# A depthwise convolution with gating on one Trainium2 core: TensorE's program without loops, and one evacuation of four on VectorE

## The chip, the core and the metric

The kernel runs on one core of a Trainium2 chip. A core has TensorE (PE; its weight loads are listed apart, as PEld), VectorE (DVE), ScalarE (ACT), GpSimd (POOL) and SyncE (SP), which here issues all the transfers. Each engine works through its own list of instructions and waits for the others through semaphores. The metric is the device time of one execution in microseconds (us).

## What is computed

The input x has 16 images of 64 channels of 256 x 256 floats. Three depthwise convolutions are added up, a gate for each channel is made from the mean of the result, and a 1x1 convolution mixes the channels:

```
xm = _dwconv(x, w7, b7, 3) + _dwconv(x, w5, b5, 2) + _dwconv(x, w3, b3, 1)
y = jnp.mean(xm, axis=(2, 3))
y = jax.nn.relu(y @ fc1_w.T + fc1_b)
y = jax.nn.sigmoid(y @ fc2_w.T + fc2_b)
x_se = xm * y[:, :, None, None]
out = jnp.einsum('nchw,oc->nohw', x_se, w1x1[:, :, 0, 0]) + b1x1[None, :, None, None]
return out + x
```

## The kernel before

The three kernels are summed to one of 7x7. An image is worked in 16 steps (`NQ`), each for a quad of four channels (`NC`). Step q of image n does two things: the convolution of quad q of image n (`conv`), and the mixing of two blocks of rows of image n-1 (`mix`), whose gate is known only when the whole image has been convolved. So there are 16 images of steps with a convolution, the first of them without mixing, and a seventeenth that only mixes.

The convolution is done on TensorE as products with banded weights (`conv_slots`, L565 to L586): 36 slots for each half `h` of the columns, and in each slot one matmul for each of the four channels `c`, into a PSUM bank of that channel; 288 matmuls a step. Weights and data are split in a high and a low part (`whi`, `wlo`, `hi`, `lo`), and three of the products are summed. In image 0 the steps take turns between two sets of four banks (`bank`, L176); in the others the second set belongs to the mixing, so that all steps use the same four conv banks. Slot 0 of a step waits bank by bank until the evacuation of the step before has freed it (`evac_done`, L578). The mixing (`mix_steps`, L588) follows the convolution in each step.

The other engines work around that. SP (L252) loads the residual rows for the mixing, stores what has been added, and loads x and the weight boxes three steps ahead. VectorE in each step (L461) adds bias and residual to the mixed rows of the step before (`add`, L434), transposes the convolved data that this step's mixing reads (`z_in`, L428), and transposes x for the next step (`x_in`, L418). ScalarE (L357) makes `hi`, `whi` and `wlo` for the next step and then evacuates the four banks one by one into Y (`evacuate`, L345): a copy with a sum over the bank (`accum_out`), from which the mean comes. A copy of Y waits until the transposes that read the old contents are through (`tz_done`). GpSimd makes `lo` (L299).

The order of the work is written out by hand; each engine's steps are straight code in all engines but TensorE. TensorE's list (`image`, L642) has the steps 0 and 15 of an image written out (in image 0 the steps 0, 1, 2 and 15), and between them a loop whose body has two steps and whose waits count with registers. Step 0 of a mixed image (`first_step`, L603) has the small matmuls of the gate between its convolution slots: L611 needs the sums of the whole image before, L615, L621 and L626 go on from it, and VectorE computes between them (L485 to L513).

Of the kernel before, what the change touches and what calls it, by code (L numbers as in the profile page):

```python
# [20 lines left out]
def conv_se_kernel(nc, x, w7, b7, w5, b5, w3, b3, fc1_w, fc1_b, fc2_w, fc2_b, w1x1, b1x1, out):  # L21
# [3 lines left out]
    ACT = mybir.ActivationFunctionType  # L25
# [34 lines left out]
    with ctx:  # L60
# [3 lines left out]
        def sem(name):  # L64
            return ctx.enter_context(nc.semaphore(name))
# [84 lines left out]
        left_done = sem("left_done")  # L150
        conv_done = sem("conv_done")
        evac_done = sem("evac_done")

        tz_done = sem("tz_done")
        mix_done = sem("mix_done")
# [15 lines left out]
        def need(eng, s, v):  # L171

            if not isinstance(v, int) or v > 0:
                eng.wait_ge(s, v)

        def bank(c, par, mix):  # L176

            return ps_other[:, c] if par and not mix else ps_conv[:, c]
# [13 lines left out]
        def more(n, q, ahead):  # L192

            return q + ahead < NQ or not (isinstance(n, int) and n == N - 1)

        def middle(tab, size, off):

# [124 lines left out]
        @block_.scalar  # L322
        def _(act):
            def x_hi(t, h):
                act.wait_ge(tin_done, 4 * t + 2 * h + 2)
                if h == 0:
                    need(act, left_done, t)
                else:
                    need(act, conv_done, 4 * t)
                nc.scalar.activation(hi[:, h, :, 0:KW], xT[:, h], ACT.Copy).then_inc(hi_done, 1)  # L330

            def w_hi(t, tt, par):
                act.wait_ge(box_loaded[par], 16 * tt + 16)
                need(act, conv_done, 4 * t - 4)
                for put in (middle, sides):
                    nc.scalar.activation(put(whi, 2 * TAB, par * TAB), (box_all if put is middle else box_halves)(par, 0),  # L336
                                         ACT.Copy).then_inc(whi_done, 1)

            def w_lo(t, par):
                need(act, wlo_used, t)  # L340
                for put in (middle, sides):
                    nc.scalar.activation(put(wlo, TAB, 0), (box_all if put is middle else box_halves)(par, 1),  # L342
                                         ACT.Copy).then_inc(wlo_done, 1)

            def evacuate(t, q, odd, mix):  # L345
                if mix:
                    act.wait_ge(tz_done, 4 * (t - NQ) + 4)
                for c in range(NC):
                    ch = NC * q + c
                    pair, half = ch // 2, ch % 2  # L350
                    dst = bass.AP(Y, (32 if odd else 1024) * pair + half,
                                  [[YN, P], [1024 if odd else 32, KW], [2, JW]])
                    act.wait_ge(conv_done, 4 * t + c + 1)
                    nc.scalar.activation(dst, bank(c, q % 2, mix).rearrange("p (j k) -> p k j", k=KW), ACT.Copy,  # L354
                                         accum_out=sums[:, odd, ch:ch + 1]).then_inc(evac_done, 1)

            def step(n, q, odd, conv, mix):  # L357
                t = NQ * n + q
                par = q % 2
                if conv:  # L360
                    x_hi(t, 1)
                if mix and q == 0:
                    act.wait_ge(se_fc2, 2 * n)
                    for h in range(2):
                        nc.scalar.activation(gate[:, h:h + 1], ps_se[:, 2 + h:3 + h], ACT.Sigmoid,  # L365
                                             bias=vecd[:, h, 1:2]).then_inc(gate_done, 1)
                if conv and more(n, q, 1):
                    w_hi(t + 1, (NQ // 2) * n + (q + 1) // 2, 1 - par)
                    x_hi(t + 1, 0)
                    w_lo(t + 1, 1 - par)  # L370
                if conv:
                    evacuate(t, q, odd, mix)

            def image(n, odd, conv, mix):
                for q in range(NQ):
                    step(n, q, odd, conv, mix)

            act.wait_ge(pads_zeroed, 6)
            w_hi(0, 0, 0)
            x_hi(0, 0)  # L380
            w_lo(0, 0)
            images(image)

        @block_.vector
        def _(dve):
# [75 lines left out]
            def step(n, q, odd, conv, mix):  # L461
                t = NQ * n + q
                par = q % 2
                mu = 2 * (t - NQ)
                head = mix and q == 0

                def adds():

                    for i in range(2):
                        if q:  # L470
                            add(n - 1, mu - 2 + i, 2 * q - 2 + i)
                        else:
                            add(n - 2, mu - 2 + i, NM - 2 + i)

                def z(b, h):

                    need(dve, mix_done, mu - 1 + b if conv or q == 0 else mu - 3 + b)
                    z_in(2 * q + b, b, h, 1 - odd, 0 if conv else q % 2)

                if mix and conv and not (q == 0 and isinstance(n, int) and n == 1):  # L480
                    adds()
                if head:
                    if not conv:
                        adds()
                    dve.wait_ge(se_sum, n)  # L485
                    nc.vector.tensor_scalar(mean[:, :], ps_se[0:C, 0:1], 1.0 / HW, bsum[:, 0:1],
                                            ALU.mult, ALU.add).then_inc(mean_done, 1)
                    dve.wait_ge(evac_done, 4 * t)
                    z(0, 0)
                    dve.wait_ge(se_fc1, n)  # L490
                    nc.vector.tensor_scalar(hid[:, :], ps_se[0:R, 1:2], fc1b[:, 0:1], 0.0,
                                            ALU.add, ALU.max).then_inc(hid_done, 1)
                    z(1, 0)
                    dve.wait_ge(gate_done, 2 * n)
                    nc.vector.tensor_tensor(gb[:, :], gate[:, :], vecd[:, :, 0], ALU.mult).then_inc(gb_done, 1)
                    need(dve, mix_done, mu)
                    for h in range(2):
                        nc.vector.tensor_scalar(w2[:, h], wbase[:, h, 0:C], gate[:, h:h + 1], None,  # L498
                                                ALU.mult).then_inc(w2_done, 1)
                    z(0, 1)  # L500
                    z(1, 1)
                elif mix:
                    for h in range(2):
                        for b in range(2):
                            z(b, h)
                tt = (NQ // 2) * n + (q + 1) // 2
                if conv and more(n, q, 1):
                    x_in(t + 1, tt, 1 - par, 0)
                if head:
                    dve.wait_ge(se_bias, n)  # L510
                    nc.vector.tensor_scalar(obias[:, :], ps_se[:, 4:5], ob1[:, 0:1], None,
                                            ALU.add).then_inc(obias_done, 1)
                    dve.wait_ge(obias_done, n)  # L513
                if conv and more(n, q, 1):
                    x_in(t + 1, tt, 1 - par, 1)
                if mix and not conv and q:
                    adds()

# [9 lines left out]
        def _(pe):  # L528
# [36 lines left out]
            def conv_slots(t, par, mix, h, a, b):  # L565
                for k in range(a, b):
# [7 lines left out]
                    if k == 24:  # L574
                        pe.wait_ge(lo_done, 2 * t + h + 1)
                    for c in range(NC):
                        if k == 0 and h == 0:
                            need(pe, evac_done, 4 * t - 3 + c if mix else 4 * t - 7 + c)  # L578
                        last = mm(bank(c, par, mix)[:, HALF * h:HALF * h + HALF], taps(w, c, par, r, s),  # L579
                                  windows(src, c, h, r, s), start=(k == 0), stop=(k == LAST))  # L580
                        if k == LAST and h == 1:
                            last.then_inc(conv_done, 1)
# [20 lines left out]
            def first_step(n, odd, conv):  # L603
# [2 lines left out]
                mu = 2 * (t - NQ)  # L606
                if conv:
                    conv_slots(t, 0, True, 0, 0, 8)
                pe.wait_ge(evac_done, 4 * t)
                need(pe, out_done, mu - 1)  # L610
                mm(ps_se[0:C, 0:1], sums[:, 1 - odd, :], ones[:, :], start=True, stop=True).then_inc(se_sum, 1)  # L611
                if conv:
# [27 lines left out]
                    mix_steps(2 * (t - NQ), 0 if conv else par)  # L640

            def image(n, odd, conv, mix):  # L642
                if mix:
                    first_step(n, odd, conv)
                else:
                    step(n, 0, 0, conv, mix)
                    step(n, 1, 1, conv, mix)
                    step(n, 2, 0, conv, mix)
                with pe.Fori(0 if mix else 1, NQ // 2 - 1) as qq:
                    step(n, 2 * qq + 1, 1, conv, mix)  # L650
                    step(n, 2 * qq + 2, 0, conv, mix)
                step(n, NQ - 1, 1, conv, mix)

            images(image)

# [22 lines left out]
```

## Time and profile before

| what | value |
|---|---|
| time, median of 3 runs | 3393.13 us (3390.66 to 3394.05) |
| time of the profiled execution | 3400.43 us |
| its span, first to last instruction | 3398.6 us |
| mean granted TensorE clock | 0.973 of full speed |
| TensorE matmuls and weight loads | 82126 each |
| moved by DMA | 853.54 MB, mean 251 GB/s |

The profile is of one execution. The busy table says how long each engine worked. The chain of waits follows the work that ended last back from the end, at each step to what released it. A wait is listed with the engine that waited, the one that ended it, the total, the number of times and the longest. "issue" is a time in which an engine waited for nothing that the profile shows. Matmuls are pipelined and their ends are modelled, so that rows of TensorE overlap.

### The profile page before, as it was taken

How to read it: one execution, taken by the hardware profiler on the slowest of the kernel's cores; microseconds unless marked ns; L12 is line 12 of the kernel's file. 1: busy time of each engine (PE TensorE's matmuls, PEld its weight loads, DVE VectorE, ACT ScalarE, POOL GpSimd, SP SyncE). 2: the span in 40 equal slices, each digit the busy share in tenths (PEclk: the TensorE clock that was granted, in tenths of full speed). 3: DMA queues.
4: the chain of work that ended last, by engine and by line, in shares of the span. 5: the costliest groups of instructions: out<-in, count | busy, mean ns of one | idle time of the engine just before them, and what ended most of it. 6: DMA issues, size and time to landing. Idle time of an engine off the chain costs nothing.

```text
span 3398.6 us, 178115 instructions
## 1 busy us (share of the span) xinstructions
PE 3152.3 (93%) x82126; PEld 2668.5 (79%) x82126; DVE 1924.2 (57%) x2687; ACT 1424.8 (42%) x3618; POOL 1197.4 (35%) x525
## 2 busy tenths in 40 slices
PE   6999999999999999999899999989999999999975
PEld 6978888787888878778787888878778787887841
DVE  3246566565655656556565655656556565565665
ACT  3644444343444444444344444434444444444410
POOL 3433333333333333333333333333333333333310
PEclk9999999999999999999999999999999999999986
DMA  5379999898998989899899998989899898898988
GB/s 147 120 193 275 264 258 275 230 276 236 276 270 241 277 242 276 242 260 277 227 277 254 269 276 234 277 240 268 246 260 276 248 276 252 254 276 241 278 224 258
DMA packets 468095, 853.54 MB, mean 251 GB/s; under 512 B 41792, under 2 KB 336704, under 8 KB 467776
## 3 DMA queue, kind: packets, MB, share of 16 engines
q1 hardware_dynamic: 467840, 850.08, 87.9%
q8 instruction: 168, 2.75, 0.3%
q14 instruction: 87, 0.71, 0.1%
HBM read 578.85 MB, written 271.06 MB: 250 GB/s over the span
## 4 chain that ended last, share of the span: by engine, by line
PE 73%; ACT 16%; issue 6%; DMA 3%; SPq 2%; DVE 1%; ACTq 0%; DVEq 0%
PE ps_conv L579 69%; ACT Y L354 15%; PE ps_mix L579 2%; DMA out_dram<-xres 2%; PE ps_mix L598 1%; SPq L233 1%; DVE xT L426 0%; DVE zT L432 0%; ACT hi L330 0%; SPq L228 0%; DMA box_scratch<-Y 0%; DVE xres L438 0%; SPq L241 0%; DVE w L498 0%; PE ps_mix L615 0%
## 5 line engine op out<-in xcount | busy, mean ns | idle before, releaser
L301 POOL TENSOR_TENSOR lo<-xT,hi 128x1088 fp32r<-128x1088 f32 x512 | 1191.3, 2327 | 2057.8 <-ACT hi L330 2057.7
L438 DVE SCALAR_TENSOR_TENSOR xres<-ps_mix,obias,xres 128x1024 f32<-128x1024 f32 x512 | 635.2, 1280 | 1269.9 <-PE ps_mix L598 1225.0
L579 PEld LDWEIGHTS ps_conv<-hi,whi 32*128 32x128 f32 x23808 | 903.2, 189 | 339.4 <-ACT Y L354 264.8
L579 PE MATMUL ps_conv<-hi,whi 32*128 32x256 f32 x23808 | 1035.7, 298 | 91.9 <-ACT Y L354 48.3
L330 ACT ACTIVATE hi<-xT 128x1088 fp32r<-128x1088 f32 x512 | 581.9, 1137 | 1043.7 <-DVE xT L426 943.3
L579 PE MATMUL ps_conv<-hi,wlo 32*128 32x256 f32 x23808 | 914.2, 290 | 42.5 <-issue 42.5
L579 PE MATMUL ps_conv<-lo,whi 32*128 32x256 f32 x23808 | 918.4, 291 | 29.9 <-issue 29.9
L579 PEld LDWEIGHTS ps_conv<-hi,wlo 32*128 32x128 f32 x23808 | 856.2, 189 | 44.2 <-issue 44.2
L579 PEld LDWEIGHTS ps_conv<-lo,whi 32*128 32x128 f32 x23808 | 860.7, 189 | 36.9 <-issue 36.5
L354 ACT ACTIVATE Y<-ps_conv 128x512 f32<-128x512 f32 x992 | 600.1, 647 | 605.9 <-PE ps_conv L579 605.9
L426 DVE STREAM_TRANSPOSE xT<-xin 128x544 f32<-128x544 f32 x1024 | 665.7, 706 | 120.9 <-POOL lo L301 120.3
L432 DVE STREAM_TRANSPOSE zT<-Y 128x512 f32<-128x512 f32 x992 | 619.0, 680 | 0.0
L598 PE MATMUL ps_mix<-zT,w 32*64 32x512 f32 x7936 | 522.6, 616 | 24.7 <-DVE xres L438 20.0
L598 PEld LDWEIGHTS ps_mix<-zT,w 32*64 32x64 f32 x7936 | 154.6, 134 | 215.7 <-issue 211.2
L354 ACT ACTIVATION_READ_ACCUMULATOR Y<-ps_conv 128x1 f32 x992 | 221.1, 223 | 0.0
L342 ACT ACTIVATE wlo<-boxes 128x160 fp32r<-128x160 f32 x512 | 140.4, 322 | 45.6 <-PE ps_conv L579 41.4
L336 ACT ACTIVATE whi<-boxes 128x160 fp32r<-128x160 f32 x512 | 152.7, 371 | 0.0
L598 PE MATMUL ps_mix<-xT,w 32*64 32x512 f32 x256 | 36.7, 933 | 24.4 <-DVE xres L438 24.4
L598 PEld LDWEIGHTS ps_mix<-xT,w 32*64 32x64 f32 x256 | 9.3, 189 | 52.3 <-issue 44.0
L365 ACT ACTIVATE gate<-ps_mix,vecd 128x1 f32<-128x1 f32 x32 | 6.6, 258 | 101.6 <-PE ps_mix L621 101.6
L579 PE MATMUL ps_mix<-hi,wlo 32*128 32x256 f32 x768 | 28.7, 288 | 1.8 <-issue 1.8
L579 PE MATMUL ps_mix<-lo,whi 32*128 32x256 f32 x768 | 28.8, 288 | 1.5 <-issue 1.5
(62 smaller groups left out, 257.7 us busy)
## 6 DMA issues: line engine op xcount, KB each, us to landing
xin<-in_x_dram SPq DMA_DIRECT2D x256, 1024.0 KB, 5.9
xres<-in_x_dram SPq DMA_DIRECT2D x1024, 256.0 KB, 7.4
out_dram<-xres SPq DMA_DIRECT2D x1024, 256.0 KB, 5.8
boxes<-box_scratch SPq DMA_DIRECT2D x256, 160.0 KB, 6.1
box_scratch<-Y SPq DMA_DIRECT2D x1, 2560.0 KB, 14.5
Y<-in_L_conv_b_dram SPq DMA_DIRECT2D x3, 0.2 KB
Y<-in_L_conv_fc_w_dram SPq DMA_DIRECT2D x2, 1.0 KB
Y<-in_L_conv_w_dram SPq DMA_DIRECT2D x1, 12.2 KB, 2.0
```

The source lines that it names most:

```text
L233: sp.dma_start(out_fours[n, m, l], xres[a:a + C, b]).then_inc(out_stored[b], 16)
L301: nc.gpsimd.tensor_tensor(lo[:, h, :, 0:KW], xT[:, h], hi[:, h, :, 0:KW].bitcast(f32), ALU.subtract).then_inc(lo_done, 1)
L330: nc.scalar.activation(hi[:, h, :, 0:KW], xT[:, h], ACT.Copy).then_inc(hi_done, 1)
L336: nc.scalar.activation(put(whi, 2 * TAB, par * TAB), (box_all if put is middle else box_halves)(par, 0), ACT.Copy).then_inc(whi_done, 1)
L342: nc.scalar.activation(put(wlo, TAB, 0), (box_all if put is middle else box_halves)(par, 1), ACT.Copy).then_inc(wlo_done, 1)
L354: nc.scalar.activation(dst, bank(c, q % 2, mix).rearrange("p (j k) -> p k j", k=KW), ACT.Copy, accum_out=sums[:, odd, ch:ch + 1]).then_inc ...
L365: nc.scalar.activation(gate[:, h:h + 1], ps_se[:, 2 + h:3 + h], ACT.Sigmoid, bias=vecd[:, h, 1:2]).then_inc(gate_done, 1)
L426: nc.vector.transpose(dst, src).then_inc(tin_done, 1)
L432: nc.vector.transpose(dst, src).then_inc(tz_done, 1)
L438: nc.vector.scalar_tensor_tensor(out=xres[:, b], in0=ps_mix[:, m % 2].rearrange("p t e -> p (t e)"), scalar=obias[:, 0:1], in1=xres[:, b], ...
L579: last = mm(bank(c, par, mix)[:, HALF * h:HALF * h + HALF], taps(w, c, par, r, s), windows(src, c, h, r, s), start=(k == 0), stop=(k == LAST))
L598: last = mm(ps_mix[a:a + C, b, r % 2], w2[32 * r:32 * r + 32, h], z_part(alt, b, h)[32 * r:32 * r + 32], start=(h == 0), stop=(h == 1))
```

## The change

TensorE's loop goes: all 16 steps of every image are written out, with constant waits. Of the four evacuations of a step ScalarE keeps the first three. The fourth channel of each quad is copied and summed by VectorE, in two instructions at the end of its step, after the transposes for the next step; they wait for the conv's end and, with mixing, for the transposes that read Y. A new semaphore `last_evac` counts them, two a step, and `evac_done` counts three a step. TensorE's slot 0 waits for `last_evac` ahead of bank 3, and the head's sum waits for both.

```diff
+        def kept(ch, odd):
+
+            return bass.AP(Y, (32 if odd else 1024) * (ch // 2) + ch % 2,
+                           [[YN, P], [1024 if odd else 32, KW], [2, JW]])
...
-                for c in range(NC):
+                for c in range(NC - 1):
                     ch = NC * q + c
...
                     act.wait_ge(conv_done, 4 * t + c + 1)
-                    nc.scalar.activation(dst, bank(c, q % 2, mix).rearrange("p (j k) -> p k j", k=KW), ACT.Copy,
+                    nc.scalar.activation(kept(ch, odd), bank(c, q % 2, mix).rearrange("p (j k) -> p k j", k=KW), ACT.Copy,
                                          accum_out=sums[:, odd, ch:ch + 1]).then_inc(evac_done, 1)
...
-                    dve.wait_ge(evac_done, 4 * t)
+                    dve.wait_ge(evac_done, 3 * t)
+                    dve.wait_ge(last_evac, 2 * t)
                     z(0, 0)
...
                     x_in(t + 1, tt, 1 - par, 1)
+                if conv:
+
+                    ch = NC * q + NC - 1
+                    dve.wait_ge(conv_done, 4 * t + 4)
+                    if mix:
+                        dve.wait_ge(tz_done, 4 * (t - NQ) + 4)
+                    src = bank(NC - 1, par, mix)
+                    nc.vector.tensor_copy(kept(ch, odd), src.rearrange("p (j k) -> p k j", k=KW)
+                                          ).then_inc(last_evac, 1)
+                    nc.vector.reduce_sum(sums[:, odd, ch:ch + 1], src, axis=mybir.AxisListType.X
+                                         ).then_inc(last_evac, 1)
...
-                        if k == 0 and h == 0:
-                            need(pe, evac_done, 4 * t - 3 + c if mix else 4 * t - 7 + c)
+                        if k == 0 and h == 0 and c < NC - 1:
+                            need(pe, evac_done, 3 * t - 2 + c if mix else 3 * t - 5 + c)
+                        if k == 0 and h == 0 and c == NC - 1:
+                            need(pe, last_evac, 2 * t if mix else 2 * t - 2)
...
-                pe.wait_ge(evac_done, 4 * t)
+                pe.wait_ge(evac_done, 3 * t)
+                pe.wait_ge(last_evac, 2 * t)
...
             def image(n, odd, conv, mix):
-                if mix:
-                    first_step(n, odd, conv)
-                else:
-                    step(n, 0, 0, conv, mix)
-                    step(n, 1, 1, conv, mix)
-                    step(n, 2, 0, conv, mix)
-                with pe.Fori(0 if mix else 1, NQ // 2 - 1) as qq:
-                    step(n, 2 * qq + 1, 1, conv, mix)
-                    step(n, 2 * qq + 2, 0, conv, mix)
-                step(n, NQ - 1, 1, conv, mix)
+                for q in range(NQ):
+                    if mix and q == 0:
+                        first_step(n, odd, conv)
+                    else:
+                        step(n, q, q % 2, conv, mix)
```

## Rows read from the trace of the kernel before

**Rows 1.** The page: busy us, share of the span, instructions of each engine.

```profile
PE 3152.3 (93%) x82126; PEld 2668.5 (79%) x82126; DVE 1924.2 (57%) x2687; ACT 1424.8 (42%) x3618; POOL 1197.4 (35%) x525
```

**Rows 2.** The page: chain that ended last, share of the span by engine.

```profile
PE 73%; ACT 16%; issue 6%; DMA 3%; SPq 2%; DVE 1%; ACTq 0%; DVEq 0%
```

**Rows 3.** Chain of waits in time, 1500 to 1530: start us, us, what.

```profile
1515.28 0.24 ACT Y L354
...
1515.78 2.01 ACT Y L354 x7
...
1517.83 9.44 PE ps_conv L579 x276
```

**Rows 4.** Timeline of the same stretch: start us, us, engine, line, operation, count [idle before].

```profile
1515.23 1.97 PE L598 MATMUL ps_mix<-zT,w 32*64 32x512 f32 x32
1515.28 0.65 ACT L354 ACTIVATE Y<-ps_conv 128x512 f32<-128x512 f32 x1 [2.24 <-PE ps_conv L579]
...
1517.13 0.50 PE L579 MATMUL ps_conv<-hi,whi 32*128 32x256 f32 x3
1517.31 2.48 DVE L438 SCALAR_TENSOR_TENSOR xres<-ps_mix,obias,xres 128x1024 f32<-128x1024 f32 x2 [4.62 <-PE ps_mix L598]
1517.52 0.26 ACT L354 ACTIVATION_READ_ACCUMULATOR Y<-ps_conv 128x1 f32 x1
...
1517.83 1.78 PE L579 MATMUL ps_conv<-hi,whi 32*128 32x256 f32 x45 [0.20 <-ACT Y L354]
...
1522.11 2.59 DVE L426 STREAM_TRANSPOSE xT<-xin 128x544 f32<-128x544 f32 x4
```

**Rows 5.** Windows: us, busy (count) of each engine, then PEclk, DMA share, GB/s.

```profile
1505.84:1517.83 11.99, 11.79 (x320) 10.13 (x320) 7.37 (x11) 5.51 (x15) 4.66 (x2) 1.00 0.94 270
...
1453.62:1469.83 16.21, 13.46 (x321) 11.58 (x321) 7.41 (x11) 5.63 (x15) 4.64 (x2) 0.89 0.80 220
...
1405.98:1469.83 63.85, 52.70 (x1293) 44.12 (x1293) 30.69 (x47) 22.71 (x59) 18.55 (x8) 0.97 0.82 223
1469.83:1600.00 130.17, 128.16 (x3501) 111.00 (x3509) 80.66 (x110) 58.83 (x149) 51.31 (x22) 1.00 0.93 269
...
3248.00:3260.00 12.00, 11.79 (x328) 10.13 (x325) 4.87 (x6) 3.50 (x9) 4.06 (x2) 1.00 0.68 158
```

**Rows 6.** Waits: first 1469.83 to 1613, twelve loop steps; then 1405.98 to 1469.83.

```profile
PE ps_conv L579 <- ACT Y L354: 2.4, 12, 0.2
...
PE ps_conv L579 <- issue: 9.1, 5, 2.5
...
PE ps_mix L598 <- issue: 1.2, 1, 1.2
```

**Rows 7.** DMA queues (packets, MB, share): whole run; then 1405 to 1470.

```profile
q8 instruction: 168, 2.75, 0.3%
...
q8 instruction: 10, 0.16, 1.1%
```

**Rows 8.** Timeline, matmuls alone, 1403 to 1470, in steps written out.

```profile
1444.40 1.80 PE L579 MATMUL ps_conv<-hi,wlo 32*128 32x256 f32 x46 [2.05 <-issue]
1445.92 1.83 PE L579 MATMUL ps_conv<-hi,whi 32*128 32x256 f32 x48
1447.48 1.34 PE L579 MATMUL ps_conv<-lo,whi 32*128 32x256 f32 x34
1450.34 0.78 PE L579 MATMUL ps_conv<-lo,whi 32*128 32x256 f32 x14 [1.53 <-issue]
...
1458.85 0.80 PE L579 MATMUL ps_conv<-hi,wlo 32*128 32x256 f32 x17 [2.54 <-issue]
```

**Rows 9.** One line's instructions: duration ns, first and last start.

```profile
L486 DVE TENSOR_SCALAR mean<-ps_mix,bsum x16: 199/202/210, 193.5 to 3266.4; 64x1 f32<-64x1 f32 x16
```

**Rows 10.** Windows in image 0, columns as in rows 5: written out, then loop.

```profile
56.37:76.37 20.00, 16.77 (x506) 16.34 (x505) 5.48 (x8) 11.26 (x28) 8.10 (x5) 1.00 0.40 125
104.00:124.00 20.00, 20.00 (x632) 20.00 (x628) 5.67 (x9) 12.71 (x34) 9.32 (x4) 1.00 0.46 148
```

**Rows 11.** Groups by line and shape: busy us, mean ns, idle before.

```profile
L438 DVE SCALAR_TENSOR_TENSOR xres<-ps_mix,obias,xres 128x1024 f32<-128x1024 f32 x512 | 635.2, 1280 | 1269.9 <-PE ps_mix L598 1225.0 <-DMA xres<-in_x_dram 44.8
...
L458 DVE COPY wbase<-ps_conv 128x256 f32<-128x256 f32 x1 | 0.4, 403 | 0.0
```

More of the change, by code:

```diff
@@ L152, in conv_se_kernel @@
         evac_done = sem("evac_done")
+        last_evac = sem("last_evac")
         tz_done = sem("tz_done")
@@ L347, in evacuate @@
                     act.wait_ge(tz_done, 4 * (t - NQ) + 4)
-                for c in range(NC):
+                for c in range(NC - 1):
                     ch = NC * q + c
-                    pair, half = ch // 2, ch % 2
-                    dst = bass.AP(Y, (32 if odd else 1024) * pair + half,
-                                  [[YN, P], [1024 if odd else 32, KW], [2, JW]])
                     act.wait_ge(conv_done, 4 * t + c + 1)
-                    nc.scalar.activation(dst, bank(c, q % 2, mix).rearrange("p (j k) -> p k j", k=KW), ACT.Copy,
+                    nc.scalar.activation(kept(ch, odd), bank(c, q % 2, mix).rearrange("p (j k) -> p k j", k=KW), ACT.Copy,
                                          accum_out=sums[:, odd, ch:ch + 1]).then_inc(evac_done, 1)
```

## The prediction

> **What bounds the kernel now.** I read the page's busy table first: TensorE is busy 93% of the span, no other engine over 57% [rows 1]. The page's chain of waits agrees, and names two things beside matmuls: ScalarE's evacuations, and 6% of the span (some 204 us) as "issue", an engine that waits for nothing the profile shows [rows 2]. The change touches both, so I looked at each in its own stretch.
>
> A loop step in the middle of an image: the chain alternates between about 2.5 us that belong to the four evacuations and 9.44 us of conv matmuls [rows 3]. The timeline shows how. The mix matmuls run from 1515.23 for 1.97 us, to about 1517.2; the next step's conv then starts on banks 0 to 2 at 1517.13, but bank 3 is only released when ScalarE's fourth evacuation and its accumulator read end at 1517.78, and the rest of the conv starts at 1517.83 [rows 4]. The waits are 0.20 us in this row, but TensorE would have reached bank 3 at about 1517.3, so the serial evacuation costs about 0.5 us in each step of 12.0 us.
>
> The second view compares stretches. A loop step is 12.0 us with 320 matmuls and 320 weight loads [rows 5]. The last step of an image, the head of the next and the first two steps after it lie outside the loop or are its first pass: together 63.85 us, 16.0 each in this image, where four loop steps are 48. The waits say where that goes: in the twelve loop steps TensorE waits 2.4 us for ScalarE and never for issue; in the four others 9.1 + 1.2 = 10.3 us for issue [rows 6].
>
> The instruction queue explains it. It moved 168 packets in the whole run, 10 of them in these four steps (0.16 MB) [rows 7], and the loop stretch has none of that queue. Four steps have 4 x 640 = 2560 TensorE instructions; 10 packets of 2.75 MB / 168 = 16 KB give 64 bytes for each, so these are TensorE's own instructions, fetched 256 at a time. The stalls sit just there: after the one that ends at 1444.40 come 46 + 48 + 34 = 128 matmuls (256 instructions with the loads), then a stall of 1.53 us, then about as many again, then one of 2.54 us [rows 8]. No branch is taken at those places: the code is straight there. Code that isn't resident arrives too late even in sequence, and a loop's body isn't fetched again.
>
> **The change part by part.**
>
> 1. *TensorE without loops.* Today 4 of 16 steps of a mixed image pay for fetching; afterwards all do. The price of one: the mean statistic's first and last instruction (16 of them) give (3266.4 - 193.5) / 15 = 204.9 us for an image [rows 9]. Less twelve loop steps of 12.0 that leaves 60.9 for four, 15.2 each. About 1 us of the four is the head's own small matmuls, so a fetched step costs 15.0, 3.0 more than a loop step; the issue waits are most of that, and a stall can also drop the clock (granted 0.89 of 2.4 GHz over the fourth step, so part of it ran at 1.2 [rows 5]). The DMA engines ran at 0.82 in the fetched stretch and 0.93 in the loop stretch [rows 5]. At 15 us the same bytes fall to 0.94 x 12 / 15 = 0.75, so a fetch should queue slightly less: I take off 0.2. That it won't be more I read from image 0, where the DMA share is only 0.40: 506 matmuls in 20 us of fetched code against 632 in the loop, 11.4 against 9.1 us for 288 [rows 10]; it still pays 2.3 us. The best case is the last image's final step, which is fetched but has no more x to load (DMA share 0.68): 12.0 us [rows 5]. So the bounds for the added cost are 0 and, if every one of 2.5 packets a step stalls by about 1.7 us (between 1.53 and 2.05 [rows 8]), 4.25; I take 2.8, near the fetched steps themselves. The register instructions that the loop used go: at most a few in 640, nothing.
>
> 2. *The fourth evacuation on VectorE.* ScalarE issues three of 0.65 us and their accumulator reads instead of four; VectorE issues 256 copies and 256 sums more. No row has a 512-column copy out of PSUM on VectorE. The nearest are a copy of 256 columns, 403 ns, and the add of 1024 with two inputs, 1280 ns [rows 11]; a line through them gives about 0.7 us, so 1.4 for both, and the upper end is 2 x 1.28 = 2.56. VectorE has nothing to do between its input transposes (2.59 us from 1522.11 in this row, 12.0 earlier for the step before) and the adds at 1517.31 [rows 4], so the pair runs from the conv's end, 1515.28, to about 1516.7, hidden under the mix matmuls, which end at 1517.2; at 2.56 it would end at 1517.84, just where bank 3 is freed today. So the gain is between 0 and 0.5 us a step, and in a step without stalls I take 0.5: bank 2's evacuation (until 1517.2) is late next, level with the mix.
>
>    The new wait for the conv stands in VectorE's queue ahead of the next step's adds, and these wait for the mix of the same step, which comes later on TensorE: nothing is held up. Behind it also stand the transposes of the next mix; they come after the adds anyway. If the pair took 2.56, the adds would slip by 0.5, and SP's stores with them. ScalarE's next hi copy comes 0.6 us sooner, off the path. SP and POOL issue the same work and no DMA is moved.
>
>    In a fetch-bound step time won at the bank is mostly waited out at the next packet: 6 of the 10 fetches of the four steps end in a counted issue wait [rows 6, 7]. I count 0.5 x 0.4 = 0.2.
>
> 3. *Sum.* Twelve steps of 15 mixed images: 180 x (2.8 - 0.2) = +468. The 60 steps fetched today: 60 x -(0.2 + 0.2) = -24. Image 0, eleven loop steps at 2.3: +25. The closing image has only mix work, waits elsewhere, and changes by nothing. Together +469. The profiled run took 3400.4 with a span of 3398.6, 7 above the median of 3393.1, so: 3869 in its own terms, 3862 in the median's; I say 3860.
>
> **A rule against this reckoning.** The rows show stalls at straight-line packet ends and none in a resident loop. The Trainium skill, "Runtime: NRT & Kernel Launch", section "Instruction fetch mechanics", says that the sequencer fetches the next block while it runs the current one, that crossing a block is mostly hidden, and that taken branches are what stalls, which is why kernels prefer full unrolling. By it the change would come out faster (rival A); the trace agrees on the 16 KB blocks and disagrees on the hiding, at least with the DMA engines this busy.
>
> **Rivals.** About 0.2% either way is what a measurement of this kernel can tell from no change.
>
> A. *Straight code is fetched in time* once no loop entry or exit disturbs it. Every mixed step is then 11.5: 180 x -0.5 - 60 x (15.2 - 11.7) = -300, so about 3090. It decides if the next packet is asked for more than one packet ahead. For it: the last image's final step. Against: six stalls in a row in four steps of straight code, each time after 256 instructions. 0.08.
>
> B. *The fetch loses its competitor.* Longer steps leave the DMA engines idle gaps, and the kernel settles where fetches just fit, near 13.0 us a step: 180 x 1.0 - 60 x 2.2 + 25 = +73, about 3465. For it: the same final step at 0.68. Against: image 0 stalls at 0.40, since its loads come in bursts. 0.10.
>
> C. *Every packet stalls*, and the clock falls again and again: 12.0 + 4.25 a step, 180 x 4.25 + 60 x 1.05 + 25 = +853, about 4245. For it: the fourth step [rows 5, 8]. Against: the average over fifteen images is 15.2. 0.12.
>
> D. *No visible change*: gains and stalls cancel; a narrow case between A and B, 0.02.
>
> **How the numbers follow.** The forecast, stalls near today's fetched steps, has 0.68; its own range is net costs of 1.8 to 3.8 a step, 3700 to 4080. To leave out no more than 2 in 10 the range goes down to about half of B's side and up to half of C's: 3580 to 4120. Faster 0.09 (A and a part of D), same 0.02, slower 0.89.
>
> **What would show it.** Right: the instruction queue with some 640 packets (164,000 TensorE instructions at 64 bytes, 16 KB each) where 168 stand now; issue waits of TensorE in all steps of an image, 128 matmuls or a multiple apart; steps of 14 to 15 us throughout; the wait of conv for ScalarE gone or taken by bank 2, and VectorE's copy and sum at about 0.7 us each ended before the mix ends. ScalarE's share falls, and DMA falls to about 220 GB/s. Wrong: steps near 11.5 us without issue waits (A), near 13 (B); or conv waiting for VectorE's sum, which would mean that the pair costs 2 us or more, or is queued behind late input transposes.

## The result, and the profile after

The changed kernel takes 3766.73 us (3758.2 to 3772.3, 4 runs) against 3391.89 us for the kernel before in the same session: a ratio of 1.1104, 95% interval 1.1077 to 1.1132. It is slower by 375 us, as forecast in sign and cause; the forecast was 3860 with a range of 3580 to 4120.

The page of the changed kernel: the busy table, the clock and DMA slices' mean, the queues, and the chain's shares by engine.

```profile
PE 3243.5 (86%) x82126; PEld 2717.6 (72%) x82126; DVE 2252.6 (60%) x3199; ACT 1289.1 (34%) x3106; POOL 1193.3 (32%) x525
...
DMA packets 468573, 861.36 MB, mean 228 GB/s; under 512 B 41792, under 2 KB 336704, under 8 KB 467776
...
q1 hardware_dynamic: 467840, 850.08, 82.0%
q8 instruction: 644, 10.55, 1.2%
...
PE 84%; issue 12%; DMA 2%; SPq 1%; DVE 0%; ACT 0%; ACTq 0%; DVEq 0%
```

TensorE does the same 82126 matmuls and idles more (busy 86% of the span against 93% [rows 1]). In the chain ScalarE's 16% has gone to nothing and "issue" has grown from 6% to 12% [rows 2]. The instruction queue moved 644 packets where it moved 168 [rows 7]; some 640 were forecast.

The waits of the whole run: the engine that waited, what ended it, total us, times, longest. First two of the kernel before, then the changed kernel.

```profile
PE ps_conv L579 <- issue: 105.7, 59, 3.6
PE ps_conv L579 <- ACT Y L354: 48.3, 228, 0.8
```

```profile
DVE Y L527 <- PE ps_conv L596: 1113.2, 233, 10.2
...
PE ps_conv L596 <- issue: 416.2, 301, 4.1
...
PE ps_mix L615 <- issue: 17.4, 23, 1.8
...
PE ps_conv L596 <- ACT Y L357: 1.0, 2, 0.8
```

TensorE's conv no longer waits for an evacuation (1.0 us in all, where it was 48.3). It waits 416 us for issue, where it was 106. The waits of conv and mix for issue grew by some 320 us, about 47 us of bank waits went, and TensorE's busy time grew by 91 us (3243.5 against 3152.3) for the same matmuls, with a mean granted clock of 0.951 against 0.973; how much of these 91 us is the clock was not separated. VectorE waits a long time for the conv; that this costs nothing is shown by the first run below.

The timeline from 1600, TensorE's matmuls and the two engines that evacuate: start us, us, engine, line, operation, count, idle time before it.

```profile
1600.35 1.43 PE L596 MATMUL ps_conv<-hi,wlo 32*128 32x256 f32 x35 [2.00 <-issue]
...
1601.49 1.84 PE L596 MATMUL ps_conv<-hi,whi 32*128 32x256 f32 x48
...
1603.05 1.71 PE L596 MATMUL ps_conv<-lo,whi 32*128 32x256 f32 x45
...
1606.56 0.40 PE L596 MATMUL ps_conv<-lo,whi 32*128 32x256 f32 x3 [1.80 <-issue]
...
1606.89 1.97 PE L615 MATMUL ps_mix<-zT,w 32*64 32x512 f32 x32
1606.98 0.63 ACT L357 ACTIVATE Y<-ps_conv 128x512 f32<-128x512 f32 x1 [1.43 <-PE ps_conv L596]
1607.05 0.69 DVE L527 COPY Y<-ps_conv 128x512 f32<-128x512 f32 x1 [6.59 <-PE ps_conv L596]
...
1607.66 0.68 DVE L529 TENSOR_REDUCE sums<-ps_conv 128x1 f32<-128x512 f32 x1
...
1608.79 1.78 PE L596 MATMUL ps_conv<-hi,whi 32*128 32x256 f32 x48
...
1615.26 0.41 PE L596 MATMUL ps_conv<-hi,wlo 32*128 32x256 f32 x5 [3.29 <-issue]
```

Between the first two stalls lie 35 + 48 + 45 = 128 matmuls, 256 instructions with their loads, one packet of 16 KB: the pattern of [rows 8], now in the middle of an image. The kept trace also has the times of the instruction packets: one lands at 1605.13 and one at 1613.84, and TensorE goes on at 1606.56 and 1615.26, 1.4 us later each time. From 200 to 3640 us TensorE's stream has 249 gaps of over 1 us between the starts of two instructions, and 239 of them end 1.2 to 1.7 us after a packet has landed. The copy and the sum take 0.69 and 0.68 us and end at 1608.34, half a microsecond before the mix does. The next conv starts at 1608.79 with all four banks at once (x48 in one row, where before three matmuls stood apart [rows 4]).

Windows of the changed kernel, columns as in [rows 5], for the step from 1608.79 and the one after it.

```profile
1608.79:1625.04 16.25, 12.96 (x329) 11.27 (x322) 8.67 (x12) 4.39 (x13) 4.67 (x2) 0.89 0.80 227
1625.04:1636.71 11.67, 11.67 (x328) 10.08 (x320) 8.67 (x12) 5.03 (x15) 4.65 (x2) 1.00 0.69 198
```

Steps are not all alike: one of 16.25 us with a stall and a spell of the lower clock (granted 0.89 of 2.4 GHz, so in part 1.2) stands beside one of 11.67 without. The forecast of 14 to 15 us throughout holds for the mean alone. The mean comes from the gate's mean, one instruction in each mixed image (first and last start).

```profile
L489 DVE TENSOR_SCALAR mean<-ps_mix,bsum x16: 199/202/211, 200.5 to 3636.4; 64x1 f32<-64x1 f32 x16
```

(3636.4 - 200.5) / 15 = 229.1 us for an image, 14.3 for a step, where it was 204.9 [rows 9].

### The profile page after: what moved, and what is told of

It reads as the page before. It is cut to its first block, busy times and chain, and to the rows that moved or that the text cites. A ratio compares the mean times of both kernels' runs of the same rounds, so it can differ in the third digit from the quotient of the medians.

```text
span 3769.6 us, 176532 instructions
## 1 busy us (share of the span) xinstructions
PE 3243.5 (86%) x82126; PEld 2717.6 (72%) x82126; DVE 2252.6 (60%) x3199; ACT 1289.1 (34%) x3106; POOL 1193.3 (32%) x525
## 4 chain that ended last, share of the span: by engine, by line
PE 84%; issue 12%; DMA 2%; SPq 1%; DVE 0%; ACT 0%; ACTq 0%; DVEq 0%
PE ps_conv L596 68%; PE ps_mix L615 13%; PE ps_mix L596 2%; DMA out_dram<-xres 2%; SPq L239 1%; SPq L234 0%; DMA box_scratch<-Y 0%; DVE xres L441 0%; SPq L247 0%; PE ps_mix L633 0%; DMA xres<-in_x_dram 0%; PE ps_mix L639 0%; PE ps_mix L644 0%; PE ps_mix L629 0%; ACT Y L357 0%
## 5 line engine op out<-in xcount | busy, mean ns | idle before, releaser
L596 PE MATMUL ps_conv<-hi,wlo 32*128 32x256 f32 x23808 | 967.4, 298 | 177.9 <-issue 177.6
L596 PE MATMUL ps_conv<-lo,whi 32*128 32x256 f32 x23808 | 968.9, 299 | 134.3 <-issue 133.8
L596 PE MATMUL ps_conv<-hi,whi 32*128 32x256 f32 x23808 | 978.0, 299 | 117.4 <-issue 104.7
L596 PEld LDWEIGHTS ps_conv<-hi,wlo 32*128 32x128 f32 x23808 | 888.6, 197 | 205.6 <-issue 205.2
L596 PEld LDWEIGHTS ps_conv<-lo,whi 32*128 32x128 f32 x23808 | 891.3, 196 | 155.8 <-issue 155.0
L527 DVE COPY Y<-ps_conv 128x512 f32<-128x512 f32 x248 | 171.4, 691 | 1113.9 <-PE ps_conv L596 1113.2
L357 ACT ACTIVATE Y<-ps_conv 128x512 f32<-128x512 f32 x744 | 453.0, 636 | 703.7 <-PE ps_conv L596 703.7
L615 PE MATMUL ps_mix<-zT,w 32*64 32x512 f32 x7936 | 553.8, 624 | 35.4 <-DVE xres L441 17.9
L529 DVE TENSOR_REDUCE sums<-ps_conv 128x1 f32<-128x512 f32 x248 | 168.9, 681 | 0.0
L357 ACT ACTIVATION_READ_ACCUMULATOR Y<-ps_conv 128x1 f32 x744 | 155.7, 209 | 0.0
```

Of the source, the lines that this page charges most:

```text
L357: nc.scalar.activation(kept(ch, odd), bank(c, q % 2, mix).rearrange("p (j k) -> p k j", k=KW), ACT.Copy, accum_out=sums[:, odd, ch:ch + 1] ...
L527: nc.vector.tensor_copy(kept(ch, odd), src.rearrange("p (j k) -> p k j", k=KW)).then_inc(last_evac, 1)
L529: nc.vector.reduce_sum(sums[:, odd, ch:ch + 1], src, axis=mybir.AxisListType.X).then_inc(last_evac, 1)
L615: last = mm(ps_mix[a:a + C, b, r % 2], w2[32 * r:32 * r + 32, h], z_part(alt, b, h)[32 * r:32 * r + 32], start=(h == 0), stop=(h == 1))
```

## The experiments

**The parts apart.** The first run keeps TensorE's loop and takes VectorE's evacuation alone:

```diff
-                for q in range(NQ):
-                    if mix and q == 0:
-                        first_step(n, odd, conv)
...
+                with pe.Fori(0 if mix else 1, NQ // 2 - 1) as qq:
+                    step(n, 2 * qq + 1, 1, conv, mix)
+                    step(n, 2 * qq + 2, 0, conv, mix)
+                step(n, NQ - 1, 1, conv, mix)
```

> TensorE keeps the loop of two steps; VectorE evacuates the fourth bank as in the changed kernel. Theory (late instruction packets cost the time, the evacuation alone gains): unstalled steps of the changed kernel last 11.4 us against 12.0, so 180 loop steps x -0.6 and 60 fetched steps x about -0.3 give -126: about 3265 us. Rival (VectorE's longer queue costs the time): at least as slow as before, 3392 us or more.

Measured: 3288.36 us, ratio 0.9705 (0.9686 to 0.9725), 97 us faster than the kernel before. The rival falls: VectorE's longer queue doesn't hold the kernel up. Its timeline in a loop step:

```profile
1499.42 2.48 DVE L441 SCALAR_TENSOR_TENSOR xres<-ps_mix,obias,xres 128x1024 f32<-128x1024 f32 x2 [0.66 <-PE ps_mix L615]
...
1508.76 1.97 PE L615 MATMUL ps_mix<-zT,w 32*64 32x512 f32 x32
1508.82 0.64 ACT L357 ACTIVATE Y<-ps_conv 128x512 f32<-128x512 f32 x1 [1.68 <-PE ps_conv L596]
1508.89 0.69 DVE L527 COPY Y<-ps_conv 128x512 f32<-128x512 f32 x1 [2.09 <-PE ps_conv L596]
...
1509.50 0.68 DVE L529 TENSOR_REDUCE sums<-ps_conv 128x1 f32<-128x512 f32 x1
...
1510.66 1.90 PE L596 MATMUL ps_conv<-hi,whi 32*128 32x256 f32 x48
...
1510.84 2.48 DVE L441 SCALAR_TENSOR_TENSOR xres<-ps_mix,obias,xres 128x1024 f32<-128x1024 f32 x2 [0.66 <-PE ps_mix L615]
```

The pair ends at 1510.18 under the mix, and conv follows mix without a gap. The adds of two steps start at 1499.42 and 1510.84, so the loop step is 11.4 us: 0.6 less, 180 x 0.6 = 108 us, more than the whole gain. The 60 fetched steps, for which 0.3 each was expected, gave next to nothing.

The second run writes TensorE out and leaves all four evacuations on ScalarE:

```diff
-                with pe.Fori(0 if mix else 1, NQ // 2 - 1) as qq:
-                    step(n, 2 * qq + 1, 1, conv, mix)
-                    step(n, 2 * qq + 2, 0, conv, mix)
...
+                for q in range(NQ):
+                    if mix and q == 0:
+                        first_step(n, odd, conv)
+                    else:
+                        step(n, q, q % 2, conv, mix)
```

> TensorE without loops; all four evacuations on ScalarE as before. Theory: the packets are late as in the changed kernel, and the bank wait is partly covered by them: 240 steps x +0.3 over the changed kernel's 3767 us, about 3840 us (3790 to 3910). Rival (straight code is fetched in time, VectorE's part costs): about 3190 us, since the fetch stalls of 60 steps go. Rival (both parts add up without overlap): 3767 + 240 x 0.6 = 3911 us.

Measured: 3777.17 us, ratio 1.1172 (1.1135 to 1.121), just below the range expected. The loss is all the unrolling's. Against the changed kernel's 1.1104 the evacuation is worth 0.7% in straight code, with intervals that all but touch, and in the profiles an image lasts the same:

```profile
L486 DVE TENSOR_SCALAR mean<-ps_mix,bsum x16: 199/202/213, 202.4 to 3639.3; 64x1 f32<-64x1 f32 x16
```

(3639.3 - 202.4) / 15 = 229.1. The waits of its conv show where the gain goes:

```profile
PE ps_conv L579 <- issue: 346.5, 292, 3.6
PE ps_conv L579 <- ACT Y L354: 41.9, 194, 1.1
```

With the evacuation on VectorE the 41.9 us become 1.0, and the 346.5 us become 416.2. What the loop turns into 97 us vanishes here almost wholly: a bank that is free sooner only brings TensorE sooner to the packet it lacks.

**Why a packet is late.** The changed kernel with less data traffic: two rows of eight of x, half of the residual and of the output are moved (1440 KB a step, or 1.47 MB; the expectation says 1.45; in place of 3.31). It leaves out the rest, which is set to zero once at the start (those lines are not shown).

```diff
-                sp.dma_start(xin[:, par, :, PAD:PAD + W], x_quads[n, q]).then_inc(x_loaded[par], 16)
+                sp.dma_start(xin[:, par, 0:2, PAD:PAD + W], x_quads[n, q][:, 0:2]).then_inc(x_loaded[par], 16)
...
-                    sp.dma_start(xres[a:a + C, b], x_fours[n, m, l]).then_inc(res_loaded[b], 16)
+                    sp.dma_start(xres[a:a + C, b, 0:Q2], x_fours[n, m, l][:, 0:Q2]).then_inc(res_loaded[b], 16)
...
-                    sp.dma_start(out_fours[n, m, l], xres[a:a + C, b]).then_inc(out_stored[b], 16)
+                    sp.dma_start(out_fours[n, m, l][:, 0:Q2], xres[a:a + C, b, 0:Q2]).then_inc(out_stored[b], 16)
```

> The changed kernel with less DMA traffic: of each quad of x two rows of eight are loaded (the rest is zero), and of the residual and the output half of each block; 1.45 MB a step in place of 3.31, all work of the engines as before. Theory (the packets queue behind data): latency falls, but image 0 still paid 2.3 us a step at a DMA share of 0.40; steps near 12.5 us, about 3360 us (3150 to 3500). Rival (a packet has a fixed latency that has nothing to do with data traffic): no change, 3767 us.

Measured: 3072.69 us (0.9076, 0.9052 to 0.9099; 2 runs), lower than the range: not a part of the stalls goes, nearly all do. The same 644 packets come in time. Its page, transfers, instruction queue and chain:

```profile
DMA packets 271965, 391.59 MB, mean 128 GB/s; under 512 B 41792, under 2 KB 140096, under 8 KB 271168
...
q8 instruction: 644, 10.55, 1.5%
...
PE 95%; DMA 2%; SPq 1%; DVE 1%; issue 0%; ACT 0%; DVEq 0%; ACTq 0%
```

And the wait of its conv for issue, over the whole run:

```profile
PE ps_conv L597 <- issue: 3.1, 8, 0.9
```

From 416.2 us in 301 waits to 3.1 us in 8, with TensorE's list unchanged. The packets themselves were no faster: by the shares of the queue, 1.2% of 16 x 3769.6 us and 1.5% of 16 x 3066.9 us, a packet took 1.1 us in both kernels. So it is before a packet moves that time is lost beside heavy traffic; when it is asked for, the profile does not show. The loop with the same light traffic was the counterpart:

> The loop of two steps with VectorE's evacuation, with the same reduced DMA traffic as the straight run before (two rows of eight of x, half of residual and output). Theory (with little data traffic straight code costs nothing): the same time as the straight code with that traffic, 3073 us within 15. Rival (the loop's code is cheaper in itself): the loop stays well under it, 3040 us or less; (the loop's register instructions and branches cost): above it, 3100 us or more.

Measured: 3064.96 us (0.9053, 0.9032 to 0.9073; 2 runs), 8 us from the straight code, with overlapping intervals. Its queue:

```profile
q8 instruction: 168, 2.75, 0.4%
```

So with less data in the way, no cost of straight code over the loop can be told here. In between, with only the x loads reduced (2.52 MB a step):

> The changed kernel with only the x loads reduced (two rows of eight, the rest zero): 2.52 MB a step in place of 3.31, residual and output whole. Theory (a packet's latency grows with the data queued ahead of it): between the two straight runs, about 3300 us (3150 to 3500), with fewer and shorter issue waits. Rival (only a nearly saturated DMA delays packets): 3073 us, as with 1.45 MB.

Measured: 3394.45 us (1.0041, 1.0015 to 1.0067). Its conv's waits for issue:

```profile
PE ps_conv L596 <- issue: 193.4, 256, 2.7
```

Windows of the changed kernel, of this run and of the first light one, from 500 to 3000:

```profile
500.00:3000.00 2500.00, 2191.74 (x56169) 1860.09 (x56168) 1529.12 (x2167) 880.08 (x2122) 811.76 (x350) 0.96 0.86 235
500.00:3000.00 2500.00, 2336.95 (x62509) 1988.95 (x62507) 1703.09 (x2412) 974.73 (x2364) 905.48 (x391) 1.00 0.78 200
500.00:3000.00 2500.00, 2482.01 (x68327) 2145.94 (x68325) 1880.88 (x2666) 1051.88 (x2576) 985.29 (x424) 1.00 0.51 131
```

So 3.1, 193 and 416 us of waits at 1.47, 2.52 and 3.31 MB a step (a DMA share of 0.51, 0.78 and 0.86): the lateness grows with the data that moves beside the packets. The zeros in x are not the reason: both light runs have the same ones, and their waits are 3.1 and 193 us. Where the data delays a packet, in the DMA engines or in the memory behind them, was not separated.

**Loops that are too long.** In mixed images a loop body of four steps, run three times, with VectorE's evacuation (shown against the loop of two steps):

```diff
-                with pe.Fori(0 if mix else 1, NQ // 2 - 1) as qq:
-                    step(n, 2 * qq + 1, 1, conv, mix)
-                    step(n, 2 * qq + 2, 0, conv, mix)
-                step(n, NQ - 1, 1, conv, mix)
+                    with pe.Fori(0, 3) as qq:
+                        for i in range(1, 5):
+                            step(n, 4 * qq + i, i % 2, conv, mix)
+                    step(n, NQ - 3, 1, conv, mix)
+                    step(n, NQ - 2, 0, conv, mix)
+                    step(n, NQ - 1, 1, conv, mix)
```

> As the loop with VectorE's evacuation, but in mixed images the loop body has four steps (some 2560 instructions, 164 KB) and runs three times; three steps are written out behind it. Theory (a body that does not stay resident is fetched again in each pass, and a packet is late wherever it is fetched): as the changed kernel, 3767 +- 40 us, with some 600 packets in TensorE's instruction queue. Rival (a loop keeps its code, whatever its size): near the loop of two steps, about 3300 us, with some 300 packets. Rival (taken branches are the cost, straight code is not): 45 taken branches back add 2 to 3 us each to the changed kernel, about 3870 us.

Measured: 3948.08 us, ratio 1.165 (1.1615 to 1.1685): 181 us slower than straight code. The body was fetched again in each pass, as expected, but the theory's 3767 is missed; a branch back is dearer than straight code. The queue and the place where a pass ends:

```profile
q8 instruction: 674, 11.04, 1.2%
```

```profile
1461.03 1.95 PE L615 MATMUL ps_mix<-zT,w 32*64 32x512 f32 x24 [0.15 <-issue]
1466.98 3.05 PE L596 MATMUL ps_conv<-hi,whi 32*128 32x256 f32 x48 [4.00 <-issue]
```

TensorE stands 4.00 us between the last mix and the first conv of the next pass. In the trace the two steps behind a branch back last 21.0 and 21.2 us on average (from one start of VectorE's copy to the next), where the changed kernel has 13.9 and 13.5; of this some comes back in the steps that follow. There are 30 such branches in images 1 to 15, so 181 / 30 = 6 us each, net. The third rival had the mechanism with half its price (and 45 branches, where two for each of 15 images are taken). The Trainium skill, "Runtime: NRT & Kernel Launch", section "Instruction fetch mechanics", says that a taken branch whose target is not resident waits for a fetch before it goes on. This trace agrees, with those 4.00 us. Naming the branch ahead of time was tried:

```diff
-                    with pe.Fori(0, 3) as qq:
+                    with nc.Fori(0, 3, engines=[pe.engine], hint_back_edge=True) as qq:
```

> The loop body of four steps again, with a hint at the top of each pass that names the loop's closing branch, so that its target can be fetched ahead. Theory (the step after a branch back lasts 21 us because the target's packet is asked for only at the branch): 30 passes x 6.5 us less, near the changed kernel, about 3755 us. Rival (the packet is late for another reason, such as the queue behind data alone): no change, 3948 us.

Measured: 3944.25 us, ratio 1.164 (1.1616 to 1.1664): no change in the time, the rival's number, though not for its reason, for the hint does something in the trace: the two steps behind a branch back fell from 21.0 and 21.2 us to 18.3 and 19.7, and the step behind the loop's end rose from 14.9 to 18.7. So about 4 us an image were gained and about 4 lost again. That at the loop's end the fetch had gone to the target that is not taken there would explain it, and is not shown.

**A version that fetches once.** If late packets are all, TensorE's code should stay resident. Images 2 to 15 became two loops around one body of two steps; the head's small matmuls stand behind a condition, and `sums` has one buffer, since the head reads it before the step's conv ends.

```diff
+                with pe.Fori(2, N) as n:
+                    with pe.Fori(0, NQ // 2) as qq:
+                        t = NQ * n + 2 * qq
...
+                        conv_slots(t, 0, True, 0, 0, 8)
+                        with pe.If(qq < 1):
...
+                            mm(ps_se[0:C, 0:1], sums[:, 0, :], ones[:, :], start=True, stop=True).then_inc(se_sum, 1)
...
+                        mix_steps(mu, 0)
+                        step(n, 2 * qq + 1, 1, True, True)
```

> TensorE's code for images 2 to 15 is one body of two steps inside two loops (images, pairs of steps), with the gate's small matmuls behind a branch that only the first pair takes; sums in one buffer; VectorE's evacuation kept. Some 1300 instructions, fetched once. Theory (late packets are all that the fetched steps pay beyond the head's own work): an image falls from 197 to 16 x 11.4 + 2.4 = 185 us, 14 images x 12 = 170 us less than the loop with VectorE's evacuation: about 3120 us, and some 60 packets. Rival (branches and register waits cost as much as the fetches): five branches in each pair of steps at 0.3 us give the gain back, about 3285 us.

Measured: 3136.28 us (3122.68 to 3152.49, 5 runs), ratio 0.9257 (0.923 to 0.9284): faster than both kernels and than the loop with VectorE's evacuation (0.9705). Its queue, its chain, and a window from 600 to 2600:

```profile
q8 instruction: 30, 0.49, 0.1%
...
PE 52%; DMA 33%; SPq 12%; issue 2%; DVE 1%; ACT 0%; ACTq 0%; DVEq 0%
```

```profile
600.00:2600.00 2000.00, 1990.04 (x54942) 1729.40 (x54942) 1498.01 (x2114) 845.43 (x2076) 794.68 (x343) 1.00 0.98 283
```

30 packets in all; in this window the clock is at full and TensorE busy for 1990 of 2000 us. The rival, that branches would eat the gain, falls. TensorE and the data are now near their limits together: the DMA engines are 98% busy at 283 GB/s, and a third of the chain is theirs.

## Why the prediction was right, point by point

*What bounds a fetched step.* Confirmed: straight code fetched beside heavy data traffic comes late, at packet boundaries, and the loop escaped that by staying resident. The rows before showed the place and the packet's size; that the data traffic is what delays a packet was only argued there, and the runs with less of it show it. The prediction read image 0 as a sign that a DMA share of 0.40 would still cost 2.3 us a step; the light run pays nothing at 0.51. Image 0 moves its bytes in bursts; in the kernel before, from 56 to 76, its DMA share in 40 slices of 0.5 us:

```profile
DMA  0010000147999999000000100000929999992000
```

That the bursts make the difference was not tested.

*Part 1, the term of 2.8 us.* This is the term that was mis-sized. The unrolling alone cost 3777.2 - 3385.2 = 392 us (the kernel before took 3385.2 in that session), 9 of it in image 0 (the first mean comes at 202.4 in place of 193.5 [rows 9]). That leaves 383 for images 1 to 15, where the prediction has 180 x 2.8 - 60 x 0.2 = 492. The starts of the fourth evacuation of each step, in the traces of the two kernels, divide it: the twelve steps of an image that had been a loop's went from 12.0 to 14.1 us on average, 2.1 more each; the four that had been fetched before went from 15.2 to 14.8.

Two steps of the working were off. "I take off 0.2" for the relief was too little: the four steps show 0.4. And "about 1 us of the four is the head's own small matmuls" has no row behind it. In the loop with light traffic, where next to nothing comes late, a head starts at 1481.25 and the step after it at 1494.74:

```profile
1469.82 1.90 PE L597 MATMUL ps_conv<-hi,whi 32*128 32x256 f32 x48
...
1481.25 1.39 PE L597 MATMUL ps_conv<-hi,whi 32*128 32x256 f32 x32
...
1494.74 2.18 PE L597 MATMUL ps_conv<-hi,whi 32*128 32x256 f32 x48
```

This head lasts 13.5 us, the step before it 11.4, so the head's own work is some 2.1 us. By that a fetched step cost (60.9 - 2.1) / 4 = 14.7 us before, 2.7 more than a loop step and not 3.0. Less 0.4 this gives 2.3; the last 0.2 down to 2.1 stays open. That steps at a lower data rate wait less is what the run with 2.52 MB bears out; that it is the reason for the 0.4 is argued and not shown.

*Part 2, the evacuation.* Copy and sum were put at 0.7 us each and took 0.69 and 0.68; hidden under the mix, as said. The gain in an unstalled step was 0.6, not 0.5. In straight code it was counted at 0.2 a step, 48 us; the profiles show none of it, the ratios 0.7%, 23 us, and the differences to the kernel before in each session, 392 and 375, 17 us.

*Image 0* was counted at +25 and cost 9 when unrolled alone. The three together: 383 + 9 - 17 (the evacuation, here what is left to the total) = 375, against 492 + 25 - 48 = 469.

*The rivals.* Straight code in time (A) needs light traffic, which this kernel doesn't have. The settling near 13.0 (B) was the right direction, and the steps went a part of the way, from 15.2 to 14.3 on average. Every packet stalling (C) did not happen; 324 counted waits of conv and mix for issue, for 644 packets, are half.

*The rule against the reckoning.* The Trainium skill's "Runtime: NRT & Kernel Launch", section "Instruction fetch mechanics", has the crossing of a block mostly hidden. The run with 1.47 MB a step agrees with it (3.1 us of waits for 644 packets), the changed kernel does not (416 us).

## What to carry to other kernels

Where data transfers keep the DMA engines busy (a share of 0.86 here), writing a loop out can cost far more than the loop's own register work: here 392 us. Count the instruction queue's packets, and look for issue waits that stand a fixed number of instructions apart. A loop body that was too long to stay (some 2560 instructions here, where some 1290 stayed) paid twice, for its packets and for the branch back. A gain elsewhere, here 97 us from the evacuation, can shrink to almost nothing as long as the same engine next waits for its own instructions, so measure the parts apart before judging a change that joins two.

## What was not expected

That packets cost next to nothing when the DMA engines are half busy: the loop and the straight code with 1.47 MB a step differ by 8 us in 3070, though one fetches 168 packets and the other 644. And that a branch back to code that isn't resident costs some 6 us net here, more than any one issue wait of the changed kernel (4.1 us at the longest).
